# Expert weights for down copied in two halves, copied blocks first in a pass, and 16 extra matmuls before the first slot

### What is the reference?

```python
x = hidden_states.reshape(-1, hidden_shape[-1])          # 1024 x 256
route = jax.nn.sigmoid(x @ router_w)
max_ind = jnp.argmax(route, axis=1)
max_prob = jnp.take_along_axis(route, max_ind[:, None], axis=1)
...
for e in range(num_experts):                             # 8 experts
    mask = (max_ind == e)[:, None]
    h = jax.nn.silu(x @ gate_w[e]) * (x @ up_w[e])       # 256 -> 512
    out = out + jnp.where(mask, h @ down_w[e], 0.0)      # 512 -> 256
out = out * max_prob
```

### What does the change do?

There are three edits, all in the expert layer.

- For all slots but the last, the copy of down's weights is split at column 512. The first half waits for a new semaphore that rises when the first of gate's two contraction chunks has ended, the second half for the end of gate.
- In each chunk of a pass the matmuls of blocks 1 to 3, with copied weights, are issued before that of block 0.
- TensorE issues 16 matmuls of the identity with itself into a PSUM bank ahead of the first slot's transposes. They wait for the fifth of the eight scatters, which has a semaphore of its own for that.

```diff
@@ scatters, GpSimd (and the three waits for all of them)
-                                        in_=ln_sb[:, t, :], in_offset=None).then_inc(S["scat_out"], 16)
+                                        in_=ln_sb[:, t, :], in_offset=None).then_inc(S["scat_mid" if t == T - 4 else "scat_out"], 16)
-            sp.wait_ge(S["scat_out"], 16 * T)
+            sp.wait_ge(S["scat_mid"], 16)
+            sp.wait_ge(S["scat_out"], 16 * (T - 1))
@@ ScalarE
+            def stage_halves(buffer, s, w):
+                weights = w[:, bass.ds(fourth[s], 1)].rearrange("p a c i -> p (a c i)")
+                act.wait_ge(S["gate_half"], s + 2)
+                act.copy(wst[buffer][2][0][:, 0:512], weights[:, 0:512])
+                act.wait_ge(S["gate_ps"], s + 2)
+                act.copy(wst[buffer][2][0][:, 512:1024], weights[:, 512:1024]).then_inc(S["wst3_ok"], 1)
             def stage_down(s):
                 if s == SLOTS - 1:
                     act.wait_ge(S["up_ps"], SLOTS)
+                    stage(s % 2, s, down_sb)
                 else:
-                    act.wait_ge(S["gate_ps"], s + 2)
-                stage(s % 2, s, down_sb)
+                    stage_halves(s % 2, s, down_sb)
@@ VectorE (stage_down as on ScalarE)
+            def stage_halves(buffer, s, w):
+                for h, done in enumerate(("gate_half", "gate_ps")):
+                    dve.wait_ge(S[done], s + 2)
+                    at = slice(512 * h, 512 * h + 512)
+                    for k in (1, 2):
+                        weights = w[:, bass.ds(expert[s, k], 1)].rearrange("p a c i -> p (a c i)")
+                        parts = wst[buffer][k - 1]
+                        ins = dve.tensor_copy(parts[h] if len(parts) == 2 else parts[0][:, at], weights[:, at])
+                ins.then_inc(S["wst_ok"], 1)
@@ TensorE, one pass
                 for c in range(chunks):
                     first, last = c == 0, c == chunks - 1
-                    pe.matmul(out[0:BR], tokens[:, c * P:c * P + BR], w[:, bass.ds(e, 1), c, :].rearrange("p a i -> p (a i)"),
-                              start=first, stop=last)
                     for k in range(1, PER):
                         rows = slice(k * BR, (k + 1) * BR)
-                        mm = pe.matmul(out[rows], tokens[:, c * P + k * BR:c * P + (k + 1) * BR], staged(k, c, chunks),
-                                       start=first, stop=last)
+                        pe.matmul(out[rows], tokens[:, c * P + k * BR:c * P + (k + 1) * BR], staged(k, c, chunks),
+                                  start=first, stop=last)
+                    mm = pe.matmul(out[0:BR], tokens[:, c * P:c * P + BR], w[:, bass.ds(e, 1), c, :].rearrange("p a i -> p (a i)"),
+                                   start=first, stop=last)
+                    if done == "gate_ps" and first:
+                        mm.then_inc(S["gate_half"], 1)
                 mm.then_inc(S[done], 1)
@@ TensorE, before the first slot
+            pe.wait_ge(S["scat_mid"], 16)
+            for _ in range(16):
+                pe.matmul(ps[0][:, 0:P], ident[:, :], ident[:, :], start=True, stop=True)
             before = None
             tokens_in(0)
```

More of the change, by code:

```diff
@@ L197, in program @@
             gam_ok adj_ok adjT_ps stat_ok base_ok x1_ok stat1_ok rstd_ok ln_ok
-            lnT_ps lnT_ok logit_ps route_ok onehot_ok rank_ps pos_ok slot_ok scat_out
-            xs_in0 xs_in1 xs_in2 xsT_ps xsT_ok gate_ps up_ps silu_ok hid_ok hidT_ps hidT_ok y_ps ys_ok wst_ok wst3_ok counts_ok ys_out0 ys_out1
+            lnT_ps lnT_ok logit_ps route_ok onehot_ok rank_ps pos_ok slot_ok scat_out scat_mid
+            xs_in0 xs_in1 xs_in2 xsT_ps xsT_ok gate_half gate_ps up_ps silu_ok hid_ok hidT_ps hidT_ok y_ps ys_ok wst_ok wst3_ok counts_ok ys_out0 ys_out1
             yg_in0 yg_in1 yg_in2 yg_in3 yg_in4 yg_in5 yg_in6 yg_in7 rope_q_in stat2_ok rstd2_ok ln2_ok ln2T_ps ln2T_ok
@@ L548, in _ @@
             stage_up(0)
-            act.wait_ge(S["scat_out"], 16 * T)
+            act.wait_ge(S["scat_mid"], 16)
+            act.wait_ge(S["scat_out"], 16 * (T - 1))
             tokens_T(0)
@@ L793, in _ @@
             dve.tensor_scalar(slot_e[:, :], slot_f[:, :], float(E - 1), None, ALU.min).then_inc(S["slot_ok"], 1)
-            dve.wait_ge(S["scat_out"], 16 * T)
+            dve.wait_ge(S["scat_mid"], 16)
+            dve.wait_ge(S["scat_out"], 16 * (T - 1))
             expert = {}
@@ L829, in stage_down @@
                     dve.wait_ge(S["up_ps"], SLOTS)
+                    stage(s % 2, s, down_sb)
                 else:
-                    dve.wait_ge(S["gate_ps"], s + 2)
-                stage(s % 2, s, down_sb)
+                    stage_halves(s % 2, s, down_sb)
             def hidden(s):
```

### What did one profiled run look like?

The page is one execution under the profiler, slowest core; times in us unless marked ns, Lnnn a source line. Parts: engine busy times, 40 slices in busy tenths (PEclk is TensorE's granted clock), DMA queues, the critical chain, the costliest instruction groups (busy, mean ns, idle before and its releaser), DMA issues.

```text
span 496.2 us, 8405 instructions
## 1 busy us (share of the span) xinstructions
PE 410.7 (83%) x2810; PEld 277.7 (56%) x2810; DVE 355.9 (72%) x855; ACT 274.0 (55%) x675; POOL 153.2 (31%) x278
## 2 busy tenths in 40 slices
PE   5878953209999945589999999999999999889974
PEld 2476632202344323466777777777777777666742
DVE  3999997314777724738788888888888885658774
ACT  4465720114777730126856666666766666657873
POOL 5977331140000016344444333344443331101100
PEclk9999975558999995789999999999999999999996
DMA  6983659850111006300000000000000000000001
GB/s 201 314 224 103 213 190 374 254 166 12 44 45 45 22 27 203 132 0 2 0 1 1 3 0 1 1 1 1 2 0 2 1 0 2 2 0 1 21 22 43
DMA packets 32649, 33.21 MB, mean 67 GB/s; under 512 B 10592, under 2 KB 27488, under 8 KB 32352
## 3 DMA queue, kind: packets, MB, share of 16 engines
q1 hardware_dynamic: 31840, 30.59, 19.7%
q0 software_dynamic: 768, 2.10, 1.2%
HBM read 27.96 MB, written 4.72 MB: 66 GB/s over the span
## 4 chain that ended last, share of the span: by engine, by line
PE 65%; DVE 20%; DMA 4%; issue 3%; ACT 3%; POOL 2%; SPq 0%; ACTq 0%; DVEq 0%; POOLq 0%
PE psum L1238 17%; PE psum L1171 10%; PE psum L1261 7%; PE psum L1250 6%; PE psum L1283 6%; DVE big L710 6%; PE psum L1271 6%; PE psum L1309 5%; DVE m L703 5%; DMA big<-moe_out,pos 2%; PE psum L1379 2%; POOL moe_in L385 1%; PE psum L1388 1%; PE psum L1196 1%; DVE stats L684 1%
## 5 line engine op out<-in xcount | busy, mean ns | idle before, releaser
L1238 PE MATMUL psum<-lnT,a_all 128*128 128x256 f32 x384 | 97.8, 408 | 6.5 <-DVE big L883 5.8
L1238 PEld LDWEIGHTS psum<-lnT,a_all 128*128 128x128 f32 x384 | 74.9, 202 | 28.5 <-issue 15.7
L883 DVE TENSOR_TENSOR big<-psum,rope_sb 128x768 f32<-128x768 f32 x64 | 58.2, 952 | 40.3 <-PE psum L1238 34.5
L404 POOL TENSOR_TENSOR big<-big 64x512 f32<-64x512 f32 x32 | 40.5, 1266 | 121.2 <-DVE big L883 121.1
L587 ACT ACTIVATE ln_sb<-psum,nmax 128x256 f32<-128x256 f32 x128 | 60.2, 481 | 16.6 <-DVE nmax L891 16.6
L900 DVE TENSOR_SCALAR ln_sb<-ln_sb,rsum 128x256 f32<-128x256 f32 x128 | 63.0, 552 | 1.1
L599 ACT COPY big<-psum 128x512 f32<-128x512 f32 x64 | 34.4, 589 | 43.2 <-PE psum L1271 43.2
L809 DVE COPY wst<-big 128x1024 f32 x45 | 30.1, 692 | 29.7 <-PE psum L1175 16.5
L891 DVE TENSOR_REDUCE nmax<-psum 128x2 f32<-128x512 f32 x64 | 41.2, 686 | 5.8 <-PE psum L1261 5.4
L519 ACT COPY ln<-big 128x1024 f32 x30 | 31.3, 1048 | 24.5 <-PE psum L1175 16.5
L405 POOL TENSOR_TENSOR big<-big 64x512 f32<-64x512 f32 x32 | 40.7, 1271 | 1.9
(11 more groups left out here) (196 smaller groups left out, 861.5 us busy)
## 6 DMA issues: line engine op xcount, KB each, us to landing
big<-in_L_ffn_gate_w_dram SPq DMA_DIRECT2D x1, 4096.0 KB, 15.8
big<-in_L_ffn_up_w_dram SPq DMA_DIRECT2D x1, 4096.0 KB, 14.3
big<-in_L_ffn_down_w_dram SPq DMA_DIRECT2D x2, 2048.0 KB, 9.0
big<-in_L_xattn_Wq_dram SPq DMA_DIRECT2D x1, 2048.0 KB, 11.7
big<-in_L_xattn_Wo_dram SPq DMA_DIRECT2D x1, 2048.0 KB, 11.1
big<-in_L_xattn_w_kc_q_dram SPq DMA_DIRECT2D x1, 1536.0 KB, 16.5
moe_in<-zero SPq DMA_DIRECT2D x1, 1280.0 KB, 6.0
ln_sb<-moe_in SPq DMA_DIRECT2D x10, 128.0 KB, 2.2
```

The lines of the kernel that those rows point to most:

```text
L883: ins = dve.tensor_tensor(prod[:, s % 2, at, :], q, rope_sb[:, k], ALU.mult)
L1238: mm = pe.matmul(ps[j // 2][:, (j % 2) * N:(j % 2 + 1) * N], a_all[:, p, c, at:at + P], lnT[:, c, b * N:(b + 1) * N], start=(c == 0), stop ...
```

### How fast was the old version?

| | |
|---|---|
| time, median of 3 runs | 494.44 us (493.49 to 496.59) |
| the profiled execution, its own time | 497.95 us |
| its span in the profile | 496.2 us |
| mean granted clock of TensorE | 0.916 |
| TensorE busy | 410.7 us (83% of the span) |
| VectorE busy | 355.9 us (72%) |
| ScalarE busy | 274.0 us (55%) |
| GpSimd busy | 153.2 us (31%) |

### What was expected?

TensorE was taken to bound the kernel once slots run (busy 49.81 of 51.00 us); 2.6 from the clock + 0.3 from the halves - 0.7 for late matmuls gave 2.2 us off 494.4, so 492.2 us, between 489.9 and 495.3.

### What happened to the run time?

The edit saved 0.55% of the run time.

The changed kernel takes 492.27 us (median of 20 runs, 490.63 to 494.02) where the kernel before took 494.69 us in the same comparison (median of 20, 493.49 to 497.75). The medians differ by 2.4 us. The ratio estimated from the same runs is 0.9945, with a 95% interval of 0.993 to 0.9959, which stands for about 2.7 us (2.0 to 3.5).

What follows compares the result with a forecast made beforehand.

Steps and rivals of the forecast that it cites:

- The first slot runs at half clock and would win 2.6 us at full clock: First slot, half clock from 110.42 to about 116.4 us: passes win 2.05 us, two pairs of transposes 0.28 us each.
- The extra matmuls may end too late, for which 0.7 us was set aside: Ahead of the first slot: mostly cold, the 16 matmuls end about 1 to 2 us after the tokens are there.
- The fear that they stay at half clock and cost more than they bring: Ahead of the first slot: matmuls take 10.6 us, tokens wait until 115 us, 4.6 us lost against 2.6 won, 496.4 us.
- The halves could win at most the 1.2 us that TensorE idles and were counted with 0.3 us, the order of the blocks with nothing: Copies of down's weights: earlier halves win 0.3 us, as extra instructions lengthen copying; block 0 last changes nothing waited for.
- The last slot's wait of 1.8 us is not touched: Last slot's down: TensorE's one wait of 1.8 us for a ScalarE copy stays, as the change leaves that copy whole.
- the sum of 2.2 us: Whole kernel: 2.6 from the clock + 0.3 from the halves - 0.7 for late matmuls, off 494.4 us.
- the 5.3 us nor the 10.6 us: The 16 extra matmuls: 5.3 us at 0.33 us each, or 10.6 us at half clock throughout and double length.

### Why was the prediction right?

Most of the measured gain comes from the 16 extra matmuls. They lift TensorE's clock from its lower to its upper level before the first slot's tokens are there. Added alone to the kernel before, they take 2.1 us off the first slot in the traces (20.17 us from the first scatter to its hidden values, 22.30 before), and the time went to 0.9972 of before (0.9952 to 0.9993). The copies in halves bring most of another 0.6 us in the slots after it. The whole change has 0.9945 (0.993 to 0.9959), 492.27 us against a forecast of 492.2.

- *The first slot runs at half clock and would win 2.6 us at full clock.* The mechanism held: the granted clock from 110.4 to 116.4 us went from 0.50 to 1.00. The size was a little too large: from the first token transposes to the first transposes of hidden values the time fell from 8.51 to 6.29 us, by 2.22 us. The prediction took all of the half-clock time of gate and up to be on the path, but the hidden values hang on the end of gate: ScalarE's copy of the next gate's weights (1.05 us) and the silu come behind it, and from the start of that copy to the product on VectorE it is 1.58 us in both kernels. What up gained mostly lengthened TensorE's wait for the hidden values, from 1.0 to 1.3 us.
- *The extra matmuls may end too late, for which 0.7 us was set aside.* They started at 104.73 us (104.4 was estimated) and took 6.19 us (5.3 was estimated), as the clock rose while they ran. The tokens' transposes started 13.89 us after the first scatter, 13.79 before: 0.1 us later. The four traces in which no matmuls end there span 13.74 to 13.83 us. The fear that they stay at half clock and cost more than they bring fell away.
- *The halves could win at most the 1.2 us that TensorE idles and were counted with 0.3 us, the order of the blocks with nothing.* This term was too small by half: the nine slots after the first took 57.82 us before and 57.21 us after. With the halves alone they took 57.27 us, so the order of the blocks is worth 0.06 us in these traces. The 1.2 us of idle was not the bound it was taken for: with the halves alone the way from up into down is shorter by 2.7 us over the nine slots. A matmul of up counts as busy for 0.59 us, but the next can start after 0.43, so a pause shows as idle time only in part. It is the copies for gate that leave so little of it. They start as late behind up as before (1.50 us, at a boundary read in both), so TensorE comes to gate earlier and waits: with the halves alone the way into gate is longer by 2.4 us over the nine slots.
- *The last slot's wait of 1.8 us is not touched.* It still is 1.7 us.

Three terms were mis-sized: 0.4 us less from the clock, 0.6 us less lost to late matmuls and 0.3 us more from the halves. Together the sum of 2.2 us was 0.5 us short of the 2.7 us that ratio and traces agree on. That the time still came within 0.1 us is partly luck: errors of the terms had opposite signs, the kernel before has a median of 494.69 us in the comparison where the forecast started from 494.4, and the two medians differ by only 2.4 us. The share of halves and order is known from the traces alone: without the matmuls they measured 0.9989 (0.9968 to 1.001), an interval that holds 1 as well.

That the clock at the moment counts, and not that the matmuls ran at all, is shown by the same 16 matmuls put some 11 us earlier: the clock rose, was back at 0.50 when the tokens came, and with all of the change but this place the time was 0.9984 of before (0.9963 to 1.0006). The Trainium skill, "TensorE: Matmul & The Clock Gate", section "What's actually happening", has the clock set by how busy TensorE has been of late, with half speed as the state of an idle array. The traces agree: 0.50 in the idle 6 us ahead of the tokens in the kernel before, and 1.00 in the first slot once the matmuls filled them.

### What carries over to other kernels?

Look at the granted clock of the first stretch of work after a long wait. If it is at the lower level there and the stretch is on the critical path, matmuls that need no data of that wait, timed to end as the data comes, give back the lost half (2.1 us here, for 0.1 us of delay); the same matmuls 11 us too early left that stretch at half clock. How short a gap is still good enough was not measured. Count as the gain only what the other engines' work in that stretch allows: the copy and the silu there took as long as before. When an earlier copy removes a pause, look for the next copy that TensorE needs and for what that one waits for: with the halves alone 2.4 of 2.7 us came back there.

### What was not expected of the hardware?

How long the first slot stays at half clock when it comes from idle differs from one execution to another: the part from the first scatter to its hidden values took 22.30 us in the kernel before, 22.98 us with the copies in halves alone, which leave this slot's passes as they were, and 22.87 us with halves and order of the blocks. The clock between 116.4 and 118 us was 1.00 in the first, 0.51 in the second and 0.50 in the third. Gate and up of a slot show in the trace as eight rounds: at half clock a round starts about 0.85 us after the one before it, at full clock 0.43. In the kernel before four of the seven distances in the first slot were at the longer value, with halves alone six. With the matmuls ending at the tokens it took 20.17 and 20.18 us. So the matmuls may be worth up to 2.8 us in one execution and not only the 2.1 us against the one traced execution of before; how often each comes is not known from single traces. The Trainium skill, "TensorE: Matmul & The Clock Gate", section "What's actually happening", calls the number of matmuls that run at half clock variable from run to run. The four and six distances of 0.85 us bear this out.

The 16 float32 matmuls of 128 x 128 by 128 columns stand in the trace as 32 records, while a transpose of the same shape stands as one. All 32 together took 6.19 us in the changed kernel, with the clock rising on the way, which is neither the 5.3 us nor the 10.6 us that the prediction had made from the 0.33 us of a transpose at half clock.
